# Stacking the low part of a 64-row operand on its high part's free partitions, with small norm operations and transposes moved

### Which function is being tuned?

```python
def _layernorm(x, axis=-1, eps=1e-05):
    m = jnp.mean(x, axis=axis, keepdims=True)
    v = jnp.var(x, axis=axis, keepdims=True)
    return (x - m) / jnp.sqrt(v + eps)

# _L0_ffn_ref: x_flat (1024, 256), HS = 64 shared columns, 64 experts of 32 columns, 6 chosen
su = x_flat @ w_shared_up
y_s, g_s = jnp.split(su, 2, axis=-1)
shared = jax.nn.silu(g_s) * y_s @ w_shared_down          # 64 hidden rows
scores = jax.nn.sigmoid(x_flat @ w_gate)
_, topk_idx = jax.lax.top_k(scores, TOPK)
...
h_r = jax.nn.silu(g_r) * v_r
out_r = jnp.einsum('ech,ehd->ecd', h_r, w_down)          # 64 experts x 32 hidden rows
...
return (shared + routed).reshape(B, T, C)

# the whole
x = x + tanh(g_xattn[0]) * _L0_xattn_ref(ctx, ctx, _layernorm(x), ...)   # convolution of products of ctx, times q
x = x + tanh(g_ffn[0]) * _L0_ffn_ref(_layernorm(x), ...)
x = x + tanh(g_xattn[1]) * _L1_xattn_ref(..., _layernorm(x), ctx)        # recurrence over the sequence
x = x + tanh(g_ffn[1]) * _L1_ffn_ref(_layernorm(x), ...)
```

### What does the change do?

For the shared rows of layer 0, VectorE writes the low part into partitions 64 to 127 of hT_hi, whose partitions 0 to 63 hold the high part; the host stores the shared down weights twice in the 128 rows. The down step then runs two full-height matmuls per batch row, one with w_hi and one with w_lo, in place of three with 64 rows; the product low x low is now in it. Beside that, the small operations on variance and mean of all norms (rstd with stats in the diff; rstd_q with stats_q and rstd2 with stats2 in the same way) go from VectorE to GpSimd, the q transposes stand ahead of convolutions 2 and 13 instead of 1 and 10, and the recurrence's transposes yT of the first two pairs stand ahead of the down group instead of behind it.

```diff
-Q_TURN = (1, 10)
+Q_TURN = (2, 13)
...
         def down_at(n, g, j):
             if n < NPAIR:
-                return D0 + (0 if g == 0 else (2 * g - 1 + j) * C)
+                return D0 + (2 * g - 1 + j) * C
...
             def rstd(n):
+                pool.wait_ge(ln_step, 4 * (n + 1))
+                pool.tensor_scalar(ve[:], mv[:, :, 1], LN_EPS, None, ALU.add).then_inc(var_ok, 1)
+                if n > 0:
+                    pool.wait_ge(xn_ok, TB * n)
+                pool.tensor_scalar(negm[:], mv[:, :, 0], -1.0, None, ALU.mult).then_inc(var_ok, 1)
                 pool.wait_ge(var_ok, 2 * (n + 1))
                 pool.tensor_tensor(rs[:], ve[:], nhalf[:, 0:TB], ALU.pow).then_inc(rs_ok, 1)
...
             def low(q):
                 pool.wait_ge(hT_hi_ok, q + 1)
-                if merged(*place(q)):
-                    pool.tensor_tensor(hT_lo[0:HS0, q % 2, 0], av[0:HS0, q % AVR, 0],
-                                       hT_hi[0:HS0, q % 2, 0].bitcast(F32), ALU.subtract).then_inc(hT_lo_ok, 1)
-                else:
-                    pool.tensor_tensor(hT_lo[:, q % 2], av[:, q % AVR], hT_hi[:, q % 2].bitcast(F32),
-                                       ALU.subtract).then_inc(hT_lo_ok, 1)
+                pool.tensor_tensor(hT_lo[:, q % 2], av[:, q % AVR], hT_hi[:, q % 2].bitcast(F32), ALU.subtract)\
+                   .then_inc(hT_lo_ok, 1)
...
-                rows = HS0 if merged(n, g) else P
-                blocks = 1 if merged(n, g) else 2
+                if merged(n, g):
+                    pe.wait_ge(stacked_ok, n + 1)
+                    for i in range(TB):
+                        for w in (w0_hi, w0_lo):
+                            mm = pe.matmul(DN[:, i, 0:C], hT_hi[:, q % 2, 0, i * P:(i + 1) * P], w[:, D0:D0 + C],
+                                           start=(w is w0_hi), stop=False)
+                        mm.then_inc(down_ps, 1)
+                    return
...
+                if q < QN and 0 <= p < 2 and g == QS[m + 1] - QS[m] - 1:
+                    yT(p)
                 if q == TURNED_AT + 1:
                     down(TURNED_AT - LAG)
                 if q >= LAG and q != TURNED_AT:
                     down(q - LAG)
                 if (m, g) in Y_BEHIND:
                     yT(Y_BEHIND[m, g])
-                if q < QN and 0 <= p < 2 and g == QS[m + 1] - QS[m] - 1:
-                    yT(p)
...
             def stats(n):
...
                 dve.wait_ge(ln_step, 4 * n + 2)
+                if n > 0:
+                    dve.wait_ge(rstd_ok, n)
                 dve.sem_inc(passed_dve, 1)
                 for i in range(TB):
                     dve.bn_aggr(mv[:, i, :], bst[:, i, :]).then_inc(ln_step, 1)
-                dve.wait_ge(ln_step, 4 * n + 4)
-                dve.sem_inc(passed_dve, 1)
-                if n > 0:
-                    dve.wait_ge(xn_ok, TB * n)
-                dve.tensor_scalar(ve[:], mv[:, :, 1], LN_EPS, None, ALU.add).then_inc(var_ok, 1)
-                dve.tensor_scalar(negm[:], mv[:, :, 0], -1.0, None, ALU.mult).then_inc(var_ok, 1)
...
+            def low_stacked(q):
+                dve.wait_ge(hT_hi_ok, q + 1)
+                dve.tensor_tensor(hT_hi[HS0:2 * HS0, q % 2, 0], av[0:HS0, q % AVR, 0],
+                                  hT_hi[0:HS0, q % 2, 0].bitcast(F32), ALU.subtract).then_inc(stacked_ok, 1)
...
                 act_of(q)
+                if q >= LAG - 1 and merged(*place(q - (LAG - 1))):
+                    low_stacked(q - (LAG - 1))
...
-        padded_rows(np.asarray(L0_ffn_w_shared_down)),
+        rows_first(np.concatenate([np.asarray(L0_ffn_w_shared_down)] * 2)),
```

More of the change, by code:

```diff
@@ L374, in build @@
         rs_ok, rs2_ok, row0_ok = sem("rs_ok"), sem("rs2_ok"), sem("row0_ok")
-        low_last_ok = sem("low_last_ok")
+        low_last_ok, stacked_ok = sem("low_last_ok"), sem("stacked_ok")
         hT_hi_ok, hT_lo_ok, down_ps = sem("hT_hi_ok"), sem("hT_lo_ok"), sem("down_ps")
@@ L539, in rstd_q @@
                 at = slice(TB * p, TB * (p + 1))
-                pool.wait_ge(qvar_ok, 2 * (min(p, len(Q_PIECES) - 1) + 1))
+                pool.wait_ge(qstep, 2 * Q_PIECES[min(p, len(Q_PIECES) - 1)][1])
+                pool.tensor_scalar(veq[:, at], mvq[:, at, 1], LN_EPS, None, ALU.add).then_inc(qvar_ok, 1)
+                pool.tensor_scalar(negmq[:, at], mvq[:, at, 0], -1.0, None, ALU.mult).then_inc(qvar_ok, 1)
+                pool.wait_ge(qvar_ok, 2 * (p + 1))
                 pool.tensor_tensor(rsq[:, at], veq[:, at], nhalf[:, at], ALU.pow).then_inc(qrstd_ok, 1)
@@ L551, in rstd2 @@
             def rstd2(p):
+                pool.wait_ge(ln2_step, 4 * (p + 1))
+                pool.tensor_scalar(ve2[:], mv2[:, :, 1], LN_EPS, None, ALU.add).then_inc(var2_ok, 1)
+                if p > 0:
+                    pool.wait_ge(xn2_ok, TB * p)
+                pool.tensor_scalar(negm2[:], mv2[:, :, 0], -1.0, None, ALU.mult).then_inc(var2_ok, 1)
                 pool.wait_ge(var2_ok, 2 * (p + 1))
@@ L645, in _ @@
                 m, g = place(q)
-                if q >= LAG - 1:
+                if q >= LAG - 1 and not merged(*place(q - (LAG - 1))):
                     low(q - (LAG - 1))
@@ L1002, in down @@
                         pe.wait_ge(x4_ok, n - NPAIR)
-                rows = HS0 if merged(n, g) else P
-                blocks = 1 if merged(n, g) else 2
+                if merged(n, g):
[6 more added lines that the diff above has]
+                    return
                 for k, h in enumerate((hT_hi, hT_lo)):
                     if k == 1 and q <= QN - LAG:
-                        pe.wait_ge(hT_lo_ok, q + 1)
+                        pe.wait_ge(hT_lo_ok, valued(q))
                     if k == 1 and q > QN - LAG:
                         pe.wait_ge(low_last_ok, q - (QN - LAG))
-                    parts = [(j, w) for j in range(blocks) for w in ((w0_hi, w0_lo), (w0_hi,))[k]]
+                    parts = [(j, w) for j in range(2) for w in ((w0_hi, w0_lo), (w0_hi,))[k]]
                     for i in range(TB):
@@ L1013, in down @@
                             at = down_at(n, g, j)
-                            mm = pe.matmul(DN[:, i, 0:C], h[0:rows, q % 2, j, i * P:(i + 1) * P], w[0:rows, at:at + C],
+                            mm = pe.matmul(DN[:, i, 0:C], h[:, q % 2, j, i * P:(i + 1) * P], w[:, at:at + C],
                                            start=(g == 0 and k == 0 and (j, w) == parts[0]),
@@ L1098, in stats_q @@
                     dve.bn_aggr(mvq[:, b, :], bstq[:, b, :]).then_inc(qstep, 1)
-                dve.wait_ge(qstep, 2 * end)
-                dve.sem_inc(passed_dve, 1)
-                dve.tensor_scalar(veq[:, first:end], mvq[:, first:end, 1], LN_EPS, None, ALU.add).then_inc(qvar_ok, 1)
-                dve.tensor_scalar(negmq[:, first:end], mvq[:, first:end, 0], -1.0, None, ALU.mult).then_inc(qvar_ok, 1)
             def patch(hp):
@@ L1245, in act_of @@
                 if q >= AVR:
-                    dve.wait_ge(hT_lo_ok, q - AVR + 1)
+                    if merged(*place(q - AVR)):
+                        dve.wait_ge(stacked_ok, place(q - AVR)[0] + 1)
+                    else:
+                        dve.wait_ge(hT_lo_ok, valued(q - AVR))
                 if by_vector(n, g):
@@ L1287, in stats2 @@
                 dve.wait_ge(ln2_step, 4 * p + 2)
+                if p > 0:
+                    dve.wait_ge(rstd2_ok, p)
                 dve.sem_inc(passed_dve, 1)
@@ L1290, in stats2 @@
                     dve.bn_aggr(mv2[:, i, :], bst2[:, i, :]).then_inc(ln2_step, 1)
[L1291 to L1296, removed]
             def scan(dst, src):
```

### What did one profiled run look like?

One profiled execution on the slowest core, in us unless ns is written; L12 is line 12 of the kernel. 1 busy time (PEld: TensorE's weight loads), 2 busy tenths in 40 slices (PEclk: granted clock), 3 DMA queues, 4 the chain that ended last, 5 costly groups with the idle time before them and its releaser, 6 DMA issues.

```text
span 336.7 us, 7032 instructions
## 1 busy us (share of the span) xinstructions
PE 328.7 (98%) x2626; PEld 320.4 (95%) x2626; DVE 218.2 (65%) x436; ACT 179.0 (53%) x284; POOL 206.8 (61%) x220
## 2 busy tenths in 40 slices
PE   6999899999999999999999999999999999999996
PEld 5888799999999999999999999999999999999996
DVE  4999999573644576967597673878398743522353
ACT  2359887352474368623866449563965226522232
POOL 4999689265883558737485757988694435333310
PEclk9999999999999999999999999999999999999999
DMA  5999999757542113220356741222120303042100
GB/s 148 331 412 389 234 216 212 153 133 238 154 136 65 33 29 106 61 66 0 98 156 189 228 134 40 62 64 53 28 78 20 96 16 95 31 81 54 41 33 31
DMA packets 27553, 39.95 MB, mean 119 GB/s; under 512 B 4288, under 2 KB 23424, under 8 KB 27520
## 3 DMA queue, kind: packets, MB, share of 16 engines
q1 hardware_dynamic: 26336, 32.93, 31.9%
q0 software_dynamic: 1152, 6.55, 9.6%
q10 hardware_dynamic: 32, 0.02, 0.0%
HBM read 38.12 MB, written 1.37 MB: 117 GB/s over the span
## 4 chain that ended last, share of the span: by engine, by line
PE 83%; DVE 10%; issue 4%; DMA 1%; DVEq 0%; ACT 0%; SPq 0%; ACTq 0%
PE U L981 48%; PE DN L1014 27%; DVE oc L1143 4%; PE M L846 3%; DVE prod L1136 2%; PE M L934 2%; DMA xs<-in_x 1%; DVE bstq L1094 1%; PE DN L889 1%; PE DN L890 1%; PE U L887 1%; PE U L890 1%; PE U L889 1%; PE DN L887 1%; DVE bst L1166 0%
## 5 line engine op out<-in xcount | busy, mean ns | idle before, releaser
L981 PE MATMUL U<-xT_hi,w_hi 128*128 128x256 f32 x488 | 127.2, 283 | 0.0
L981 PE MATMUL U<-xT_hi,w_lo 128*128 128x256 f32 x488 | 125.2, 280 | 0.0
L577 POOL TENSOR_TENSOR hT_lo<-av,hT_hi 128x512 fp32r<-128x512 f32 x55 | 75.7, 1376 | 55.8 <-ACT hT_hi L791 55.7
L981 PE MATMUL U<-xT_lo,w_hi 128*128 128x256 f32 x488 | 96.7, 280 | 0.0
L981 PEld LDWEIGHTS U<-xT_hi,w_hi 128*128 128x128 f32 x488 | 92.0, 189 | 0.6
L981 PEld LDWEIGHTS U<-xT_hi,w_lo 128*128 128x128 f32 x488 | 92.1, 189 | 0.2
L981 PEld LDWEIGHTS U<-xT_lo,w_hi 128*128 128x128 f32 x488 | 74.3, 188 | 0.0
L791 ACT ACTIVATE hT_hi<-av 128x512 fp32r<-128x512 f32 x60 | 37.9, 632 | 60.1 <-PE DN L1014 59.9
L1251 DVE TENSOR_TENSOR sil<-G,U 128x512 f32<-128x512 f32 x44 | 30.1, 684 | 56.0 <-PE U L981 48.9
L1014 PE MATMUL DN<-w_hi,hT_hi 128*128 128x256 f32 (+1 forms) x248 | 63.8, 290 | 0.1
L1014 PE MATMUL DN<-w_lo,hT_hi 128*128 128x256 f32 (+1 forms) x248 | 61.5, 281 | 0.0
(11 more groups left out here) (147 smaller groups left out, 481.0 us busy)
## 6 DMA issues: line engine op xcount, KB each, us to landing
G<-gate_rows SPq DMA_DIRECT2D x136, 64.0 KB, 2.1
w_raw<-in_w SPq DMA_DIRECT2D x8, 800.0 KB, 15.1
w_lo<-in_w POOLq DMA_DIRECT2D x8, 800.0 KB, 9.9
w_raw<-in_w SPq DMA_DIRECT2D x10, 512.0 KB, 4.3
G<-gate_rows SPq DMA_DIRECT2D x16, 128.0 KB, 3.1
tz<-taps_with_d SPq DMA_DIRECT2D x1, 1024.0 KB, 9.8
ct<-in_ctx_t SPq DMA_DIRECT2D x4, 256.0 KB, 4.9
out_x<-xs SPq DMA_DIRECT2D x8, 128.0 KB, 1.8
```

Of the source, the lines that this page charges most:

```text
L577: pool.tensor_tensor(hT_lo[:, q % 2], av[:, q % AVR], hT_hi[:, q % 2].bitcast(F32), ALU.subtract).then_inc(hT_lo_ok, 1)
L981: mm = pe.matmul(dst, w[:, col + t * step:col + t * step + P], xp[:, n % 2, t, :], start=(i == 0), stop=(i == len(parts) - 1))
```

### What were the times without the change?

| | |
|---|---|
| time, median of 3 runs (lowest, highest) | 338.75 us (338.46, 338.81) |
| the profiled execution's own time | 338.44 us |
| its span | 336.7 us |
| TensorE busy | 328.7 us (98%) |
| VectorE busy | 218.2 us (65%) |
| ScalarE busy | 179.0 us (53%) |
| GpSimd busy | 206.8 us (61%) |
| chain that ended last: TensorE / VectorE / issue | 83% / 10% / 4% |
| granted TensorE clock | 1.00 |

### Faster or slower?

New time over old: 1.0067, so slower.

The changed kernel took 340.76 us (median of 10 executions, 338.89 to 343.14) against 338.61 us (10 executions, 338.21 to 339.19): ratio 1.0067, 95% interval 1.0040 to 1.0095. It is slower, where it was forecast 2 us faster. It also spreads over 4.3 us where the kernel before spread over 1.0 us.

What follows compares the result with a forecast made beforehand. TensorE, busy 98% of the span, was taken to bound the kernel at full clock. 338.75 - 1.7 (shared rows) - 0.3 (start) - 0.2 (recurrence's transposes) + 0.2 (norms) = 336.75; forecast 336.7 us, range 335.4 to 338.0.

Steps and rivals of the forecast that it cites:

- the term for the moved q transposes: Convolution stage: q transposes one convolution later, VectorE's first product about 1 us later; 0.3 us left of the 0.5 us gain.
- Four full matmuls for six of 64 rows: Shared down group, each of layer 0's four pairs: between 0.9 and 2.1 us saved in all, taken as 1.7 us.
- VectorE's subtraction: Shared rows of layer 0: waits for a finished ScalarE copy, result read a whole up group later; free.
- The first convolution: Kernel start: four small operations leave VectorE's queue ahead of the outer product, so the convolution starts 0.5 us sooner.
- The recurrence's transposes: First two pairs: put beside other transposes of the same kind, they save perhaps 0.2 us in all.
- GpSimd's longer norms: Longer norm chains may add 0.2 us to TensorE's 0.54 us wait ahead of one group of transposes.
- the strongest way to a slower end: Every pair: GpSimd's small variance operations make normed rows late, eight 0.4 us waits outweigh the matmuls; 339.8 us, chance of slower 0.05.

Runs made afterwards that it cites:

- stacked rows alone: Kernel before with only the shared rows' low part put under the high part by VectorE, four full down matmuls for six 64-row ones: 338.10 us, ratio 0.9976.

### Why was the prediction wrong?

**The main cause.** The q transposes of the convolution's second half went from convolution 10 to 13. ScalarE copies their results out of PSUM, and its queue is in order: five pairs of weight copies of 3.0 us each stand behind that, and the first layer norm of the experts behind them. All of it came 4.1 us later (norm at 42.97 instead of 38.88 us), and TensorE, whose own next work is the transposes of that norm's rows, waited 3.6 us instead of 0.2 us. With that move alone the kernel before took 343.66 instead of 338.81 us; with it taken back the changed kernel took 337.58 instead of 340.76 us; and with the move kept but one pair of weight copies put behind the norm it took 335.98 us, where the kernel before took 339.02 us beside it.

In the profiles the changed kernel is 3.14 us behind at the second pair's transposes (66.81 against 63.67 us) and still so at the first shared group; it loses another 0.77 us up to the second shared group, then gains 0.34, 1.17 and 0.46 us in the stretches behind it: 3.14 + 0.77 - 0.34 - 1.17 - 0.46 = 1.94 us at the last group.

The Trainium skill, "TensorE: Matmul & The Clock Gate", section "Architectural detail: the array is 16× 32×32, not 1× 128×128", says that ScalarE and VectorE work their queues strictly first in, first out. The trace agrees: the q copies, the first weight copy and the norm moved by 4.08, 4.08 and 4.09 us.

**The step that failed** is the term for the moved q transposes. The prediction let them "come one convolution later", charged that to VectorE's first product, and left 0.3 us of a 0.5 us gain. It costed the first of the two moves only. The second, from convolution 10 to 13, got no term at all, and it cost a wait of 3.6 us. Nobody needs the second half's q before convolution 16, so it looked free; what was not asked is what else waits behind its copy on the engine that makes it. The rows to see it were in the trace of the kernel before: ScalarE went without a gap from the copy at 22.80 us to the norm at 38.88 us, and TensorE already waited 0.2 us there, so it had nothing to spare.

**The spread.** In the profile of the move alone the granted clock fell to 0.50, that is to 1.2 GHz, while TensorE stood still, and from the end of the wait to the first up matmul 4.18 us passed (44.80 to 48.98 us) against 2.75 us in the changed kernel's profile at full clock (44.10 to 46.85 us), 1.4 us more. Of the changed kernel's ten executions the two with a mean clock of 1.000 took 338.89 and 340.39 us, the six with 0.994 or 0.995 took 340.00 to 341.15 us, the two with 0.990 took 343.05 and 343.14 us. With the transposes put back all ten executions had a mean clock of 1.000, and with the norm ahead of the fifth weight copies all four. So much of the spread goes with the clock and with the long wait. Where in the changed kernel's slower executions the clock fell is not shown, as its one profile kept the full clock. The long wait is also not the only occasion: with the stacked rows alone, without it, one execution of ten had a mean clock of 0.995 and took 342.05 us. The Trainium skill, the same page, section "What's actually happening", has the gate give 1.2 GHz to an idle array; the profile of the move alone agrees, and that of the changed kernel shows that a wait of the same length can also leave the clock full.

**Four full matmuls for six of 64 rows**, taken with 1.7 us: the size was right for the matmuls by themselves. With the stacked rows alone, the first shared group with what stands behind it, up to the next down group, shortened by 0.47 us (4.82 against 5.29), the stretches from the second to the third and from the third to the fourth shared group by 0.41 us (37.14 against 37.55) and 0.42 us (38.39 against 38.81), and from the fourth to the last group by 0.58 us: 1.9 us in all. But the kernel took only 0.7 us less (338.10 against 338.81 us in the same comparison; 1.1 us less by the span), because of what came with it.

**VectorE's subtraction**, taken as free, was not. With the stacked rows alone it cost TensorE 0.6 us at the first pair (79.32 against 78.75 us, 0.4 us of it a visible wait), where VectorE still had the convolution's last products in its queue and the subtraction took 1.22 us; put behind them it took 0.42 us, and TensorE reached the place at 78.66 us. In the whole change this loss does not show: from the second pair's transposes to the first shared group it took 15.08 us, as before. Another 0.85 us went on the way to the second shared group (from the first full group behind the first shared one 114.15 - 84.14 = 30.01 us, before 113.20 - 84.04 = 29.16 us), with a new wait of 0.7 us for GpSimd's hT_lo. This loss stayed when the subtraction was put behind the products (wait 0.9 us) and is in the changed kernel too (0.9 us). The gate rows that GpSimd needs ahead of it landed late, and three weight loads issued 0.8 us later ahead of them fit that; the cause is not shown.

**The first convolution**, forecast to start 0.5 us sooner, did not: in the changed kernel's profile the warm transposes lasted 6.35 us instead of 5.06 us, and the convolution behind them began at 8.55 instead of 8.36 us, without waiting for VectorE. In the profiles of the changed kernel with the transposes put back and with the norm ahead of the fifth weight copies they lasted 5.21 and 5.64 us, and the convolution began at 7.95 and 7.85 us. So VectorE did give the 0.4 to 0.5 us, and a longer start of TensorE took them in this profile; why the start varies, from 5.06 to 6.35 us over the eight kernels, is not shown.

**The recurrence's transposes** were valued at 0.2 us and GpSimd's longer norms were charged 0.2 us at the wait of 0.54 us behind 160 us. In the changed kernel that wait is gone, and the stretch from the third to the fourth shared group is 1.17 us shorter (37.64 against 38.81 us), 0.75 us more than with the stacked rows alone. The norm operations did not do it: with them alone the stretch was 38.92 us. That the transposes' new place did, filling the time in which the normed rows were awaited, fits the order of the queue but was not run by itself.

**The norm operations on GpSimd** cost 0.9 us alone (339.69 against 338.81 us), 0.6 us of it by the first 64 us (64.29 against 63.67 us), 0.4 us as a new wait for VectorE's sums xs at 263 us. The prediction had named them as the strongest way to a slower end, with eight late norms of 0.4 us each. No wait for normed rows at the later pairs grew, so it was the wrong part of the change: with all of them on GpSimd and the transposes back at 1 and 10 the kernel was faster than before.

### What carries over to other kernels?

When a step moves in one engine's order, follow its result to the engine that consumes it, and read what stands behind that consumer in its queue, not only who needs the result. A consumer that nobody is waiting for can still be the head of a queue on whose tail the bound engine waits. A diff with several constants moved needs a term for each one, also for the one that looks idle. And where an engine is nearly full in one stage, a small operation handed to it as free needs a look at what stands behind it in its queue and at what runs beside it.

### What did the runs show of the hardware?

The same subtraction on VectorE (64 partitions, 256 elements, two operands in SBUF) took 0.42 us with no GpSimd operation beside it and up to 1.22 us when it began while a tensor_tensor of GpSimd ran. The Trainium skill, "GPSIMD Engine Reference", section "1. Specifications", says that GpSimd's interfaces to SBUF are shared with VectorE and that operations with two inputs from SBUF contend; the traces agree, and they show the form of it. The subtraction was not slowed evenly, it ended 0.27 to 0.29 us behind GpSimd's operation, however early it had begun:

| kernel | GpSimd's operation, us | subtraction, us | its length | ends behind GpSimd's |
|---|---|---|---|---|
| stacked rows alone, first pair | 69.97 to 71.24 | 70.29 to 71.51 | 1.22 | 0.27 |
| changed, norm ahead of the fifth copies, first pair | 70.21 to 71.48 | 70.58 to 71.77 | 1.19 | 0.29 |
| changed, first pair | 72.80 to 74.07 | 73.49 to 74.35 | 0.86 | 0.28 |
| stacked rows alone, fourth pair | 186.18 to 187.48 | 187.10 to 187.76 | 0.66 | 0.28 |
| changed, transposes back at 1 and 10, first pair | 71.11 to 72.51 | 70.96 to 71.38 | 0.42 | began first |

In the last row the subtraction began first and took its 0.42 us, and GpSimd's operation took 1.40 us instead of 1.27 us.

An idle time of 3.6 us of TensorE went in one profile with 6.8 us at a granted clock of 0.50 and in another with none of it lost. With this wait the ten executions spread over 4.3 us, with the transposes put back and the wait gone over 1.6 us.
